# Two router groups of the first expert layer move in among the expert tiles; row statistics, weight corrections and row scatters are put in another order

**Profiler page.** The page is one execution under the profiler, slowest core; times in us unless marked ns, Lnnn a source line. Parts: engine busy times, 40 slices in busy tenths (PEclk is TensorE's granted clock), DMA queues, the critical chain, the costliest instruction groups (busy, mean ns, idle before and its releaser), DMA issues.

```text
span 720.1 us, 18750 instructions
## 1 busy us (share of the span) xinstructions
PE 500.5 (70%) x6235; PEld 340.7 (47%) x6235; DVE 513.0 (71%) x2557; ACT 312.0 (43%) x602; POOL 338.3 (47%) x341
## 2 busy tenths in 40 slices
PE   3443688997558989888988879575668779977000
PEld 2332566775425555545555545343337557756000
DVE  7777577885759788888889978575617568766622
ACT  1002477875225545555555433232236258765000
POOL 3767455363455454454634212545542410266774
PEclk9999999999769999999999988687788789999555
DMA  9921354653917172625344215101202235554522
GB/s 274 355 93 60 100 165 135 164 154 88 282 41 250 30 239 71 199 88 183 124 142 146 95 60 186 42 28 40 61 30 71 84 104 143 142 143 118 140 80 62
DMA packets 107378, 90.26 MB, mean 125 GB/s; under 512 B 11041, under 2 KB 99618, under 8 KB 106914
## 3 DMA queue, kind: packets, MB, share of 16 engines
q1 hardware_dynamic: 72706, 59.84, 27.1%
q0 software_dynamic: 8192, 16.79, 7.8%
q10 hardware_dynamic: 26400, 12.61, 6.0%
HBM read 47.25 MB, written 41.94 MB: 124 GB/s over the span
## 4 chain that ended last, share of the span: by engine, by line
PE 38%; DVE 26%; issue 15%; another core or an unknown queue 5%; POOL 5%; ACT 4%; DMA 3%; ACTq 2%; DVEq 0%; SPq 0%; POOLq 0%
PE banks L1639 9%; DVE by_token L852 7%; POOL by_token L511 4%; PE banks L1650 4%; PE banks L1403 3%; PE banks L1627 3%; PE banks L1545 2%; PE banks L1303 2%; PE banks L1379 2%; PE banks L1353 2%; DVE st L953 2%; PE banks L1328 1%; PE banks L1381 1%; PE banks L1344 1%
## 5 line engine op out<-in xcount | busy, mean ns | idle before, releaser
L567 POOL DMA_INDIRECT rows_by_expert<-by_token,posi x120 | 118.1, 984 | 106.5 <-DVE posi L1030 38.2
L852 DVE CUSTOM_DVE_ANT_0 by_token<-banks,konst_sb 128x128 f32<-128x128 f32 (+1 forms) x512 | 146.9, 352 | 29.1 <-PE banks L1303 22.4
L1639 PE MATMUL banks<-xT,pT 128*64 128x128 f32 x1536 | 113.7, 290 | 28.7 <-ACT xT L790 11.1
L671 ACT ACTIVATE pT<-banks 128x1536 f32<-128x1536 f32 x64 | 92.8, 1450 | 58.9 <-PE banks L1381 50.8
L1639 PEld LDWEIGHTS banks<-xT,pT 128*64 128x64 f32 x1536 | 88.1, 143 | 50.1 <-issue 31.8
L511 POOL DMA_INDIRECT yg<-results_by_tile,tilepos x64 | 61.9, 967 | 80.5 <-PE banks L1381 41.0
L784 ACT ACTIVATE pT<-w_experts 128x384 f32 x192 | 89.8, 516 | 16.2 <-PE banks L1650 6.6
L511 POOL DMA_INDIRECT by_token<-results_by_tile,tilepos x64 | 61.7, 964 | 70.6 <-DMA results_by_tile<-ysb 42.4
L1197 DVE SCALAR_TENSOR_TENSOR sig<-banks,sig 128x256 f32<-128x256 f32 x96 | 40.3, 420 | 46.2 <-ACT sig L794 30.4
L1650 PE MATMUL banks<-pT,gT 128*64 128x128 f32 x768 | 63.8, 283 | 2.5 <-DVE gT L1200 1.4
L665 ACT ACTIVATE mT<-banks 128x256 bf16<-128x256 f32 x64 | 24.6, 384 | 87.8 <-PE banks L1328 77.2
(11 more groups left out here) (160 smaller groups left out, 1010.9 us busy)
## 6 DMA issues: line engine op xcount, KB each, us to landing
xt<-rows_by_expert SPq DMA_DIRECT2D x192, 64.0 KB
results_by_tile<-ysb ACTq DMA_DIRECT2D x96, 128.0 KB
q_stack<-q_by_part SPq DMA_DIRECT2D x8, 1024.0 KB
k_stack<-k_by_part SPq DMA_DIRECT2D x8, 1024.0 KB
q_by_part<-q_parts SPq DMA_DIRECT2D x16, 384.0 KB, 3.0
k_by_part<-k_parts SPq DMA_DIRECT2D x16, 384.0 KB
x_resident<-in_x SPq DMA_DIRECT2D x8, 256.0 KB, 6.2
w_experts<-in_w_gu SPq DMA_DIRECT2D x1, 2048.0 KB
```

The lines of the kernel that those rows point to most:

```text
L567: pool.indirect_dma_start(out=rows_dram, out_offset=bass.IndirectOffsetOnAxis(ap=posi[:, c:c + 1], axis=0), in_=rows_of(f, q)[:, j // TOPK ...
L671: nc.scalar.activation(pT[:, s % 2, :], banks[:, 3:6, :].rearrange("p a q -> p (a q)"), ACT.Exp, scale=SCALE).then_inc(a_exp, 1)
L852: last = nc.vector.tensor_tensor_reduce(masked[:, (3 * g + qt) * P:(3 * g + 2 * qt + 1) * P], of, lag, 1.0, NEG * NEG_BELOW, ALU.add, ALU. ...
L1639: last = nc.tensor.matmul(bank[2 + k % 2][h * HALF:(h + 1) * HALF, at:at + P], w_tile[:, 2 * k + i, which * F + h * HALF:which * F + (h + ...
```

**Timings so far.**

| what | value |
|---|---|
| median of 3 runs | 723.98 us |
| profiled execution, its own time | 722.65 us |
| its span | 720.1 us |
| mean granted clock of TensorE | 0.891 of full |
| PE busy | 500.5 us (70%) |
| DVE busy | 513.0 us (71%) |
| ACT busy | 312.0 us (43%) |
| POOL busy | 338.3 us (47%) |

**Task.**

```python
def moe(xt):                                   # 16 experts, top 2, F = 128
    logits = xt @ Wg.T + bg
    top_vals, top_idx = jax.lax.top_k(logits, 2)
    cw = einsum('tk,tke->te', softmax(top_vals), one_hot(top_idx, 16))
    gu = einsum('th,ehf->tef', xt, Wgu) + bgu
    gate, up = minimum(gu[..., ::2], 7.0), clip(gu[..., 1::2], -7.0, 7.0)
    gated = (up + 1.0) * gate * sigmoid(1.702 * gate)
    out_e = einsum('tef,efh->teh', gated, Wd) + bd
    return einsum('teh,te->th', out_e, cw)
x = x + 0.5 * moe(layernorm(x))
x = x + attention(layernorm(x))
x = x + 0.5 * moe(layernorm(x))
```

**Modification.** The two sides stay at four groups each. In the first layer only groups 0 to 5 are routed ahead of the pairs. Groups 6 and 7, the table of the second side, both `in_tiles`, `adjust_attention` and the sigmoids of the token weights run between the pairs of pass 0, which is now unrolled. The statistics of groups 4 to 7 (`spread_of(3)`) move from behind group 0 to behind group 2. The four weight corrections move from groups 3, 4, 5, 6 to groups 3, 4, 4, 5. Scatters are paced by six router events a group (five before), and the last ones by more events of the pairs. The table of the second side is fetched by SP after the loads of pass 0 instead of ahead of them. Groups 6 and 7 use the PSUM banks 4 and 5.

```diff
+SPLIT = (4, NQ // SIDES)
+LATE = 6
+LATE_END = 4 * len(LATE_GROUPS)
...
 # PSUM banks
         def turn_bank(f, q):
-            return bank[7] if merged(f, q) else bank[4 + q % 2] if f == 1 else bank[q % 2]
+            return bank[7] if merged(f, q) else bank[4 + q % 2] if shared_bank(f, q) else bank[q % 2]
...
 # SP
                 load_turn(first, 0)
-                if f == 0:
-                    table_of(second)
                 experts(first)
-                if f == 1:
-                    table_of(second)
+                table_of(second)
...
 # GpSimd
                     scatter(0, range(0, 3))
-                    root(0, len(GROUPS) - 1, *GROUPS[-1])
-                    by_router = [pace for q in range(1, NQ) for pace in [(s_logit, q + 1)] * 2 + [(s_rank, q + 1)] * 3]
-                    by_pairs = [pace for k in range(1, PAIRS) for pace in [(s_xTp, k)] + [(s_y, k - 3)] * (k in (5, 9, 13, 17))]
-                    scatter(0, range(3, 64), by_router + by_pairs[0:61 - len(by_router)])
+                    router_events = (s_xnTp, s_xnT, s_logit, s_mask, s_rank, s_pos)
+                    by_router = [(event, q + 1) for q in range(1, LATE) for event in router_events]
+                    by_pairs = [pace for k in range(1, PAIRS_TO[1]) for pace in [(s_xTp, k)] + [(s_y, k - 3)] * (k > 3) + [(s_xT, k)] * (k % 3 == 0 or k <= 3)]
+                    scatter(0, range(3, 14), by_router[0:11])
+                    root(0, len(GROUPS) - 1, *GROUPS[-1])
+                    scatter(0, range(14, 64), (by_router[11:] + by_pairs)[0:50])
...
 # ScalarE
+                def first_layer(p, t, k):
+                    at = t * DUOS + k
+                    if p == 0 and at % 4 == 0 and at < LATE_END:
+                        evac_xn(0, LATE + at // 4)
+                    if p == 0 and at == LATE_END:
+                        weigh_tokens()
+                    first_pair(p, t, k)
...
 # VectorE, ahead of the pairs
-                    for q in range(NQ):
-                        if 0 < q < NQ - 1:
+                    of_group = {3: (0,), 4: (1, 2), 5: (3,)}
+                    for q in range(LATE):
+                        if 0 < q != 3:
                             normalise(q + 1)
                         read_logits(q)
                         top2(q)
...
-                        if q == 2:
-                            adjust_attention()
-                        if 3 <= q < 7:
-                            adjust(q - 3)
+                        if q == 3:
+                            normalise(q + 1)
+                        for n in of_group.get(q, ()):
+                            adjust(n)
                         read_ranks(q)
                         positions(q)
-                        if q == 0:
-                            spread_of(3)
-                        if q == QSIDE - 1:
+                        if q == SPLIT[0] - 1:
                             table(0)
-                    table(1)
+                        if q == 3 - 1:
+                            spread_of(3)
...
 # VectorE, among the pairs
+                def first_layer(p, t, k):
+                    at = t * DUOS + k
+                    if p == 0:
+                        q = LATE + at // 4
+                        if at % 4 == 1 and at < LATE_END:
+                            read_logits(q)
+                            top2(q)
+                        if at % 4 == 2 and at < LATE_END - 4:
+                            normalise(q + 1)
+                        if at % 4 == 0 and 4 <= at <= LATE_END:
+                            read_ranks(q - 1)
+                            positions(q - 1)
+                        if at == 3:
+                            adjust_attention()
+                        if at == LATE_END + 1:
+                            table_counts(1)
+                        if at == LATE_END + 3:
+                            table_rest(1)
+                        if at == LATE_END + 4:
+                            halve_weights()
+                        if at == LATE_END + 5:
+                            in_tiles(0)
+                        if at == LATE_END + 6:
+                            in_tiles(1)
+                    first_pair(p, t, k)
...
 # TensorE
-                    for q in range(NQ + 1):
-                        if q < NQ:
+                    for q in range(LATE + 1):
+                        if q < LATE:
                             transposes(q)
                             logits(q)
                         if q != 1:
                             ranks(max(q - 1, 0))
-                        if q == QSIDE:
+                        if q == SPLIT[0]:
                             table(0)
-                    table(1)
+                def first_layer(p, t, k):
+                    at = t * DUOS + k
+                    if p == 0:
+                        q = LATE + at // 4
+                        if at % 4 == 0 and at < LATE_END:
+                            transposes(q)
+                            logits(q)
+                        if at % 4 == 3 and at < LATE_END:
+                            ranks(q)
+                        if at == LATE_END - 1:
+                            counts(1)
+                        if at == LATE_END + 2:
+                            sums(1)
+                    first_pair(p, t, k)
...
 # the passes: pass 0 is unrolled now, as pass 2 was
-        if p == SIDES:
-            for t in range(TURNS):
+        if p % SIDES == 0:
+            for t in range(TURNS[p]):
                 turn(p, t)
             continue
```

More of the change, by code:

```diff
@@ L35 @@
 SIDES = 2
[L36 to L40, removed]
+SPLIT = (4, NQ // SIDES)
+LATE = 6
+SIDE_QUADS = [lo_hi for split in SPLIT for lo_hi in ((0, split), (split, NQ))]
+TILES = [(hi - lo) * QUAD * TOPK + E for lo, hi in SIDE_QUADS]
+MOST_TILES = max(TILES)
+REGION = max(hi - lo for lo, hi in SIDE_QUADS) * QUAD * P + P
+TABW = 2 * MOST_TILES
 LAST = C - 1
@@ L43 @@
 DUOS = UNROLL // 2
-TURNS = TILES // UNROLL
-PAIRS = TILES // 2
+TURNS = [tiles // UNROLL for tiles in TILES]
+TURNS_TO = [sum(TURNS[0:p]) for p in range(2 * SIDES + 1)]
+PAIRS_TO = [turns * DUOS for turns in TURNS_TO]
+SCATTERS_TO = [sum((SIDE_QUADS[p][1] - SIDE_QUADS[p][0]) * QUAD * TOPK for p in range(g, 2 * SIDES, SIDES) if p <= last) for last in range(2 * SIDES)
+               for g in (last % SIDES,)]
+LATE_GROUPS = range(LATE, NQ)
+LATE_END = 4 * len(LATE_GROUPS)
 ALPHA, LIMIT, EPS = 1.702, 7.0, 1e-5
@@ L255, in rows_of, with side_of, before, late @@
             return by_token[:, at:at + QUAD * C].rearrange("p (n c) -> p n c", c=C)
-        def before(q):
-            return q + q // QSIDE
+        def side_of(f, q):
+            return int(q >= SPLIT[f])
+        def before(f, q):
+            return f * (NQ + SIDES) + q + side_of(f, q)
+        def late(f, q):
+            return f == 0 and q >= LATE
+        def shared_bank(f, q):
+            return f == 1 or late(f, q)
         def xnT_of(f, q):
@@ L457, in experts @@
                 if p == SIDES:
-                    for t in range(1, TURNS):
+                    for t in range(1, TURNS[p]):
                         load_turn(p, t)
@@ L461, in experts @@
                 load_turn(p, 1)
-                with sp.Fori(2, TURNS) as t:
+                with sp.Fori(2, TURNS[p]) as t:
                     load_turn(p, t)
@@ L593, in _ @@
                     every = range(QUAD * TOPK)
-                    of_first = [(s_y, PAIRS + 2 + j) for j in every]
-                    of_second = [(s_y, PAIRS + 10 + j + j // 4 * 2) for j in every]
+                    of_first = [(s_y, PAIRS_TO[1] + 2 + j) for j in every]
+                    of_second = [(s_y, PAIRS_TO[1] + 10 + j + j // 4 * 2) for j in every]
                     gather_pair(0, every, of_first)
@@ L639, in _ @@
                     for q in range(NQ):
[L640 to L643, removed]
+                        if q in (0, SPLIT[1]):
+                            stored(SIDES + side_of(1, q))
+                        paces = [(s_y, PAIRS_TO[3] + 4 + (q * QUAD * TOPK + j) * 2 // 3) for j in range(QUAD * TOPK)] if q < SPLIT[1] else None
+                        gather(1, q, last_results[:, q * QUAD * TOPK:(q + 1) * QUAD * TOPK, :], s_got[q], range(QUAD * TOPK), paces)
         def attention_scalar(act, router):
@@ L1745, in slot @@
             turn, k2 = t + pair // DUOS, pair % DUOS
-            if isinstance(turn, int) and turn >= TURNS:
+            if isinstance(turn, int) and turn >= TURNS[p]:
                 continue
@@ L1749, in slot @@
                 if p % SIDES:
-                    step(p - 1, turn + TURNS, k2)
+                    step(p - 1, turn + TURNS[p - 1], k2)
                 continue
@@ L1767, in expert_passes @@
         turn(p, 1)
-        with eng.Fori(2, TURNS - peeled) as t:
+        with eng.Fori(2, TURNS[p] - peeled) as t:
             if chain:
@@ L1772, in expert_passes @@
         if chain:
-            chain[0].end(TURNS - peeled - 2)
```

(5 more changed lines are left out.)

140 lines of the change are left out of this document (67 added, 73 removed).

**Effect.** The edit cost 1.9% of the run time.

The changed kernel takes 737.51 us (median of 10 runs, 734.61 to 741.5) against 723.38 us for the kernel before (10 runs, 721.76 to 730.13). The ratio is 1.0192, 95% interval [1.0158, 1.0225]: the change makes the kernel about 14 us slower.

A forecast was written before the change was run, and what follows sets the result against it. The prediction took VectorE's routing to set the pace ahead of the pairs. The first product 18 us earlier, less 10 us lost over pass 0, left 8 us: 716 us, range 709 to 723 us.

The forecast's parts named there:

- What TensorE, VectorE and the rest pay for the moved work: In pass 0, the moved router, table and weight work makes TensorE and VectorE wait for one another: 10 us lost.
- the first product should come about 18 us earlier: Ahead of pass 0, 24 us of VectorE-paced routing and other work leave the way; net gain about 18 us.
- the price of the new order and the new pacing ahead of the pairs: Ahead of group 5's ranks: one weight correction, about 1.2 us, added; moved statistics mostly fill 3.3 us of VectorE idle time.
- the 7 us of landing, loads and fill: Between group 5's ranks and the first pair: last scatter's landing, tile loads and pipeline filling, some 7 us, no longer hidden.
- Nothing later gives them back: After pass 0, no later stretch changes the balance; the 8 us left stay as the kernel's gain.
- The strongest other way: Unrolled pass 0 waits for instructions and moved steps stall both engines: 21 us longer, about 727 us; slower given 0.12.

**Why the prediction was wrong.**

**The main cause.** The change lets the row scatters of the first layer go out in runs, back to back, beside the first 13 expert pairs; in such a run the other engines see TensorE's signals microseconds late, and pass 0 gets holes. Four lengths of the first 13 steps from product to product show it: 28.6 us in the kernel before; 41.6 us in the kernel before when only its scatters are paced like the change's and no step is moved (+13.0); 35.2 us in the changed kernel when its scatters are held back until late in the pass, with all moved steps in place (+6.6); 49.7 us in the changed kernel (+21.1). The two parts alone add up to 19.6 of these 21.1 us. The other way round, with the scatters thinned out in the changed kernel, its 13 steps fall to 37.8 us (-11.9). So the pacing of the scatters makes 12 to 13 of the 21.1 us, and the rest goes with the moved work. What counts is that they go out in runs, not how many go out in a given time: from 80 to 120 us the kernel before issues 23 and the changed one 24.

**What TensorE, VectorE and the rest pay for the moved work: about right.** The prediction counted 10 us lost over pass 0 for routing two groups, the second table and the token weights among the pairs. With no scatters beside them the first 22 steps of the changed pass 0 take 4.4 us longer than before (51.1 against 46.7 us); that stretch of the kernel before has scatters of its own, which this comparison takes away too, so the work itself may cost more. With the scatters thinned to about the pace of the kernel before they take 10.8 us longer (57.5 us). The 10 us lie between the two; no run isolates the work.

**The scatters among the pairs: the missing term.** The prediction has no price for them at all; it read the new pacing as a matter of when the last scatter lands. It is the largest item of the longer pass 0. With the pacing thinned out in the changed kernel the first 22 steps fell from 65.9 to 57.5 us. The kernel as a whole gained little by that, and stayed at 1.0134 of the time before against 1.0192, as the last scatters then held up the tiles of the second side and the last step took 6.3 us.

**The start: the step "the first product should come about 18 us earlier" failed.** It comes 3.2 us earlier (79.2 against 82.4 us). The move itself buys about what was forecast: with groups 6 and 7 put back ahead of the pairs the changed kernel has its first product at 96.9 us, 17.7 us later. What failed is the price of the new order and the new pacing ahead of the pairs, which the prediction put at one weight correction of 1.2 us, less idle time that the moved statistics would fill. With these alone, and no group moved, the kernel before has its first product at 96.8 us, 14.4 us later.

In the changed kernel two terms show it. The ranks of group 5 were taken at 57.55 us, their time in the kernel before, and are read at 65.51 us, 8.0 us later. Group 2's ranks are ready on TensorE 3.15 us earlier than before, but VectorE reads them no earlier (34.47 against 34.38 us), 1.3 us after a run of scatters has ended, and stands idle for 6.60 us ahead of that, where the statistics used to be. It does the statistics after it, from 35.53 to 40.53 us; GpSimd then takes their root, group 4 is normalised, and TensorE, which has group 4's transposes and logits ahead of group 3's ranks, gives these for 48.85 us, not 41.19. The statistics' place is not the only cause, as group 5's ranks come at 66.81 us with the statistics put back behind group 0, and at 65.09 us when statistics, root and normalisation all keep the order of the kernel before and only the pacing is new (one more weight correction, 1.2 us, is ahead of them there). The other term is the way from these ranks to the first pair: 12.9 us, not the 7 us of landing, loads and fill. The last scatter of the first side starts at 67.99 us, SP is released at 70.22 us, the first tile has landed at 73.35 us and the first pair's sigmoid ends at 78.27 us.

GpSimd's own chain left no room for 18 us, by an estimate from the rows of the changed kernel: 32 scatters that begin at 16.64 us and follow one another every 1.26 us, with the root of 2.93 us among them, put the start of the last at 59 us at best, and from there to the first product it took 11.2 us. That makes 70 us, where the forecast needed 64. In no run did the last scatter of the first side start before 66.0 us.

**"Nothing later gives them back": nearly.** Pass 1 and attention together are 4.3 us shorter, the end 1.4 us longer. Where attention gains was not looked into.

**The strongest other way: near in the length of pass 0, by luck.** The prediction's way to a slower kernel was that the unrolled pass 0 waits for its instructions and the moved steps stall both engines one after the other, which would add 21 us to pass 0 and end at 727 us. Pass 0 did grow by 19.0 us, but unrolling alone left it at 49.0 us and the kernel at 0.9958 of its time, and the larger part of the growth came from the scatters. The time is 737.5 us, as the start did not come earlier.

**The sum.** Predicted: 18 us earlier, 10 us lost, 8 us net. Measured in the traces: 3.2 us earlier, 19.0 us lost in pass 0, 3 us regained later, 12.8 us slower.

**The clock makes it worse.** After the holes TensorE's granted clock falls to its lower level, 1.2 of 2.4 GHz (0.50 from 108 to 114 us; 1.00 in the kernel before), and a gate-and-up block takes 1.91 us at 89.33 us and 1.09 us at 101.81 us. This is a consequence: with the scatters thinned out the clock is 1.00 from 80 to 120 us.

**What stays open.** That a run of scatters delays the signals is shown in both kernels; by what path inside the chip is not. Nor does every long step of the changed kernel lie on a run: its longest, of 6.6 us around 86 to 92 us, has a moved group's logits and a lowered clock in it (0.69 from 90 to 96 us). And no run has the new order ahead of the pairs with the old pacing, so how the later start divides between the two is not shown.

**What to carry to other kernels.**

Indirect transfers that GpSimd issues beside a latency-bound pipeline need a price of their own: pace them by an event that comes once a step, so that they cannot catch up in runs, look in the trace for waits put down to "remote" while they run, and see that the last of them still lands before the stage that reads the rows. When work is taken off an engine ahead of a stage, look first for what else ends there (here GpSimd's scatter chain, two microseconds later than before). And an idle stretch is filled only by work that is placed ahead of the wait that makes it.

**What the runs showed of the hardware that was not expected.**

- Back-to-back indirect scatters (0.96 us each and 0.30 us between them) beside tile loads and stores, in the kernel before with the denser pacing: a matmul block that ended at 85.01 us was seen by ScalarE at 88.9 us, after the run of six had ended at 87.51 us. In the changed kernel ScalarE waits from 80 to 120 us for "remote" signals 4.4 us at its sigmoids and 5.4 us at the copies of a pair's weights (`pT`); with the scatters kept away none of its waits there is put down so.
- The kernel before has long steps under such runs in its second layer too: eight scatters, started back to back from 553.3 to 562.2 us, lie over a step of 9.4 us (556.5 to 565.9 us), and eight from 569.8 to 578.7 us over one of 8.0 us (574.6 to 582.6 us), where most steps take 1.5 to 3.1 us. The change doesn't touch them. These pairs carry router work as well, and no run held the scatters away from them.
- In these stretches TensorE also issues slowly: the eight matmuls of a down block take 0.64 us at 116.23 us in the changed kernel, and the next block's eight run from 119.71 to 122.29 us, under a run of scatters.
